# Two encoders in one launch: the last third of a text step's up projection, its gelu and a table load move past the step boundary

### Which function is being tuned?

```python
h = layer_norm(emb_word[input_ids] + emb_pos[:S][None], emb_ln_s, emb_ln_b)
for l in range(4):
    q, k, v = heads(h @ Wq[l] + bq[l]), heads(h @ Wk[l] + bk[l]), heads(h @ Wv[l] + bv[l])
    a = band_attention(q, k, v, mask)          # softmax over keys within +-64 tokens
    h = layer_norm(h + a @ Wo[l] + bo[l], ln1_s[l], ln1_b[l])
    f = gelu(h @ W1[l] + b1[l])                # 192 -> 768, exact gelu
    h = layer_norm(h + f @ W2[l] + b2[l], ln2_s[l], ln2_b[l])
...
h = concatenate([image_tokens, h], axis=1)     # 36 + 128 tokens
h = h + attention(layernorm(h))                # one joint layer, 12 heads
h = h + ffn(layernorm(h))
```

### What does the change do?

The third part of the up projection of pair s-1 no longer ends step s. It stands in step s+1, between the weighing and the value projection. Its gelu and the dummy exponential that loads the table stand in step s+1 too, behind the two copies of what was weighed. On TensorE the turning of groups 4 and 5 and the projection of the last queries and keys change places around the two parts that stay; on ScalarE the copy of group 5 comes ahead of the second gelu. The same work is done.

```diff
@@ ScalarE, step(s)
                 if not first:
                     weighed_out(s - 1, second)
+                if not first and not second:
+                    gelu(s - 2, 2)
+                    a.activation(table[:], ones_row[0:1, 0:1], ACT.Exp)
                 values(s, first)
                 prob(s, 0)
                 prob(s, 1)
...
                 if not first:
                     gelu(s - 1, 0, second)
                 prob_T(s, 4, first)
+                prob_T(s, 5, first)
                 if not first:
                     gelu(s - 1, 1)
-                prob_T(s, 5, first)
-                if not first:
-                    gelu(s - 1, 2)
-                    a.activation(table[:], ones_row[0:1, 0:1], ACT.Exp)
...
             step(STEPS - 1, False, last=True)
             weighed_out(STEPS - 1, False)
+            gelu(STEPS - 2, 2)
+            a.activation(table[:], ones_row[0:1, 0:1], ACT.Exp)
             transposed_attention(STEPS - 1, False)
@@ TensorE, step(s)
                 score(s, 0, first)
                 if y is not None:
                     weigh(y)
+                if z is not None:
+                    mlp_up(z, 2)
                 project_v(s, z is not None)
...
                 if y is not None:
                     mlp_up(y, 0)
+                transpose_probs(s, 4)
                 if not last:
                     project_qk4(s + 1)
-                transpose_probs(s, 4)
+                transpose_probs(s, 5)
                 if y is not None:
                     mlp_up(y, 1)
-                transpose_probs(s, 5)
-                if y is not None:
-                    mlp_up(y, 2)
...
             weigh(STEPS - 1)
+            mlp_up(STEPS - 2, 2)
             for u in range(2):
                 j_transpose(0, u, True)
```

### What does the profiler show before the change?

One profiled execution on the slowest core, in us unless ns is written; L12 is line 12 of the kernel. 1 busy time (PEld: TensorE's weight loads), 2 busy tenths in 40 slices (PEclk: granted clock), 3 DMA queues, 4 the chain that ended last, 5 costly groups with the idle time before them and its releaser, 6 DMA issues.

```text
span 734.0 us, 14962 instructions
## 1 busy us (share of the span) xinstructions
PE 667.9 (91%) x5240; PEld 578.4 (79%) x5240; DVE 457.4 (62%) x1043; ACT 370.9 (51%) x672; POOL 231.1 (31%) x301
## 2 busy tenths in 40 slices
PE   0698999999999999999999878989899999999996
PEld 0476788778877887888788767978799888998995
DVE  2575667666776677666767555365744777677731
ACT  0144654675466546654665441353543656664740
POOL 2553334333343434343434233212211233133100
PEclk9998999999999999999999988886956999999998
DMA  7910010011020011200110002320201011101000
GB/s 135 238 36 1 2 18 8 8 49 39 4 24 0 24 32 43 24 0 8 49 43 5 21 25 63 78 76 22 42 1 21 8 27 21 27 7 27 1 8 15
DMA packets 59197, 23.50 MB, mean 32 GB/s; under 512 B 44983, under 2 KB 58333, under 8 KB 59170
## 3 DMA queue, kind: packets, MB, share of 16 engines
q1 hardware_dynamic: 58786, 22.36, 13.5%
q0 software_dynamic: 384, 0.79, 0.8%
HBM read 18.10 MB, written 5.04 MB: 32 GB/s over the span
## 4 chain that ended last, share of the span: by engine, by line
PE 68%; ACT 14%; DVE 10%; issue 5%; SPq 2%; DMA 1%; POOL 1%; DVEq 0%; ACTq 0%; POOLq 0%
PE banks_m L1361 9%; PE banks_m L1592 5%; PE banks_s L1279 5%; PE banks_m L1351 5%; PE banks_m L1224 4%; PE banks_m L1245 4%; PE banks_s L1571 4%; PE banks_m L1556 4%; PE banks_m L1331 4%; PE banks_m L1262 3%; PE banks_m L1305 3%; PE banks_s L1579 3%; PE banks_s L1288 3%; PE banks_m L1545 2%; PE banks_s L1454 2%
## 5 line engine op out<-in xcount | busy, mean ns | idle before, releaser
L478 POOL TENSOR_TENSOR ps<-ps,mx 128x512 f32<-128x512 f32 x96 | 100.1, 1043 | 210.4 <-DVE mx L880 210.4
L877 DVE TENSOR_TENSOR ps<-banks_s,mask 128x512 f32<-128x512 f32 x96 | 65.4, 682 | 52.2 <-PE banks_s L1279 47.0
L1351 PE MATMUL banks_m<-h1T,w 97*128 97x256 f32 (+1 forms) x384 | 94.1, 389 | 0.8 <-DVE h1T L955 0.8
L650 ACT ACTIVATE pT<-banks_s 128x512 f32<-128x512 f32 x96 | 54.0, 596 | 70.5 <-PE banks_s L1288 70.5
L1351 PEld LDWEIGHTS banks_m<-h1T,w 97*128 97x128 f32 (+1 forms) x384 | 72.3, 195 | 10.7 <-DVE h1T L955 1.0
L741 ACT ACTIVATE ps<-ps 82x492 f32<-82x492 f32 x64 | 39.2, 612 | 80.8 <-DVE ps L1099 80.6
L644 ACT ACTIVATE ps<-ps 128x512 f32<-128x512 f32 x96 | 60.0, 627 | 24.3 <-POOL ps L478 24.2
L1592 PE MATMUL banks_m<-jva,pT 82*82 82x17 f32 x768 | 70.9, 233 | 0.6
L1592 PEld LDWEIGHTS banks_m<-jva,pT 82*82 82x82 f32 x768 | 69.0, 169 | 1.9 <-ACT pT L747 1.9
L1361 PE MATMUL banks_m<-w,f 128*128 128x192 f32 x384 | 68.9, 330 | 0.0
L1288 PE MATMUL banks_s<-ident,ps 128*128 128x128 f32 x384 | 58.0, 282 | 11.1 <-ACT ps L644 11.1
(11 more groups left out here) (148 smaller groups left out, 1250.9 us busy)
## 6 DMA issues: line engine op xcount, KB each, us to landing
w<-in_w SPq DMA_DIRECT2D x8, 576.0 KB, 4.2
ln<-in_ln SPq DMA_DIRECT2D x8, 192.0 KB, 3.0
jw<-in_jw SPq DMA_DIRECT2D x2, 576.0 KB
hid<-joined SPq DMA_DIRECT2D x8, 120.0 KB
q_dram<-qkv SPq DMA_DIRECT2D x8, 120.0 KB
k_dram<-qkv SPq DMA_DIRECT2D x8, 120.0 KB
v_dram<-qkv SPq DMA_DIRECT2D x8, 120.0 KB
hid<-q_dram SPq DMA_DIRECT2D x8, 120.0 KB
```

The lines of the kernel that those rows point to most:

```text
L478: g.tensor_tensor(ps[i][:], ps[i][:], m, ALU.subtract).then_inc(s_centred, 1)
L650: a.activation(pT[i][:].rearrange("p r t -> p (r t)"), turned_bank(i), ACT.Copy).then_inc(s_pT, 1)
L877: v.tensor_tensor(ps[i][:].rearrange("p (u j) t -> p u j t", u=2), score_bank(i).rearrange("p (u j t) -> p u j t", u=2, j=2), m, ALU.add). ...
L1351: i = t.matmul(up_at(y, c)[:, q * 2 * T:(q + 1) * 2 * T], w1[0:kdim(k), k, m * 128:(m + 1) * 128], h1T[0:kdim(k), k, :], start=(k == 0), s ...
```

### What were the times without the change?

| what | value |
|---|---|
| time, median of 3 runs | 733.13 us (730.33 to 733.24) |
| profiled execution, its own time | 735.83 us |
| its span | 734.0 us |
| TensorE matmul busy | 667.9 us (91%) |
| VectorE busy | 457.4 us (62%) |
| ScalarE busy | 370.9 us (51%) |
| GpSimd busy | 231.1 us (31%) |
| mean granted TensorE clock | 0.947 |

### What happened to the run time?

New time over old: 1.0458, so slower.

The kernel after takes 765.9 us (median of 4 runs, 764.61 to 767.11), the kernel before 732.94 us beside it. The ratio is 1.0458, with a 95% interval of 1.0427 to 1.0489: 33.0 us slower. Medians and ranges here hold all runs; ratios and their intervals leave out single slow runs, over 1.5% above the fastest of their kernel (one run in each of two experiments).

The account below looks back on a forecast made before the run. TensorE was taken as nearly full (23.65 of 24.68 us), the chain passing through ScalarE at the step's end and VectorE after turning back. 0.85 + 2.1 = 2.95 us over 14 steps, about +42: 733 + 42 = 775 us, between 758 and 787.

Parts of the forecast that it names:

- The step's end: Step's end up to the scores: gelu 1 out saves about 0.5, query copy about 1.35 later; scores start 0.85 us later.
- The stall: TensorE at the step's end: turning of group 4 waits for exponential 4, ending at 250.91; stalls about 0.75 us.
- what the turning itself adds: TensorE at the step's end: turning group 4 ahead of the projection takes 0.6 us, delaying the query copy further.
- Behind the scores: Behind the weighing: the moved third plus ScalarE's gelu 2, load and dummy exponential cost 2.1 us a step.
- The first term: Behind the weighing on TensorE: the moved third, say 1.75 us, stands in full before value projection and turning back.
- The push: Late exponential 0 puts group 0's turning about 2.55 us later, pushing the attention's turning: 2.1 us, not 1.75.
- The rest of the step gives nothing back: Rest of the step: TensorE works almost without a gap, so nothing is given back.
- The sum: Whole kernel: 0.85 + 2.1 = 2.95 us a step, 14 steps with the moved third, about +42 us.
- The strongest way to the other side: Query copy not held up, scores 0.5 us earlier in 14 steps, third hides in idle: about 726 us; faster 0.04.

### Why was the prediction right, and what was mis-sized?

**The main cause.** The change makes a text step 2.55 us longer, 24.68 to 27.23, by two mechanisms in different places of the step. Over the 13 steps from 2 to 14 that is 33.1 us. The medians differ by 33.0; that the two agree so closely is partly chance, as the rest of the run moved too, in both directions (below, under the sum).

1. *The swap on TensorE.* The turning of probability group 4 now stands ahead of the projection of the last queries and keys. It waits 0.81 us for the exponential of that group, where before the projection filled TensorE, and so ScalarE's copy of these queries (the query copy) starts 1.07 us later. From that copy on the chain to the next scores is ScalarE's. With the swap alone put into the kernel before, a step took 25.74 us, 1.06 more, and the time was 751.17 us. With it alone undone in the kernel after, a step took 26.16 us, 1.07 less, and the time was 755.57 us.
2. *The third behind the weighing.* At the step's end the up projection's last third ran while the scores waited for ScalarE anyway. With half of its matmuls left out there, the step stayed at 24.68 us and TensorE's wait ahead of the scores grew from 0.50 to 1.37. In its new place it stands between the weighing and the turning back, on which VectorE's normalisation and then the attention's turning hang. With the same half left out there a step took 26.36 us, 0.87 less. The old place is not free under every order, though: with the whole third put back there in the kernel after, the swap left as it is, the scores started 1.17 us later and the step took 26.82 us. The way from the scores to the attention's turning grew by 1.91 us in all, 6.09 to 8.00.

Against these stands one gain, the second gelu (gelu 1) out of ScalarE's chain to the scores: 0.50 us, the amount by which the end of the step was shorter than before once the swap was undone. With the small rest of 0.07, the sum is 1.07 - 0.50 + 1.91 + 0.07 = 2.55 us.

**The step's end: right in mechanism, 0.28 us too dear.** The prediction had the scores 0.85 us later: the query copy 1.35 later, less 0.5 for gelu 1. Measured: 0.57, from 1.07 less 0.50. The stall was sized well (0.75 against 0.81). The term that was mis-sized is what the turning itself adds. It was taken as 0.6 us; the projection's weight loads started 0.39 us behind the turning's (242.72, 243.11) and then took 0.74 us instead of 0.84, so it added under 0.3.

**Behind the scores: right, 0.2 us too dear.** The prediction gave the way from the scores to the attention's turning 2.1 us more: 1.75 for TensorE's third, and 0.35 because exponential 0 comes late behind the gelu and the load, and the turning of probability group 0, which stands ahead of the attention's turning on TensorE, pushes it. Measured: 1.91. The first term was right: VectorE's normalisation ended 1.73 us later behind the scores (6.04 to 7.77). The push was mis-sized: the turning of group 0 started 2.42 us later (2.55 forecast), at 255.81, and the attention's followed at once at 256.20, which is 0.18 us behind the point at which the normalisation alone would have let it start (0.05 us behind its end at 255.97, as before). With the matmuls back at the step's end and only gelu 2 and the table load left behind the weighing, exponential 0 still came late, and the attention's turning followed the scores after 6.43 us instead of 6.09. So ScalarE's part costs 0.34 us by itself; with the third in its new place it adds 0.18.

**The rest of the step gives nothing back: right.** From the attention's turning to the next up projection it is 11.24 us against 11.17.

**The sum: about 42 us forecast, 33.0 measured.** The forecast was 14 steps of 2.95 us, about 41. Thirteen of them lie ahead of the last query copy, 38.4 us by the forecast. In the profiled executions that copy comes 35.3 us later (399.61 to 434.94): 33.1 from the 13 steps, 1.1 from one step that took 28.33 us, with a mean granted clock of 0.93 around it, and 1.1 from the step ahead of them, which has the swap but not the moved third. So 3 us of the error lie there. What follows the last query copy, the fourteenth of these steps and the joint layer, took 329.8 us instead of 334.4, where the forecast had 3 us more; its granted clock was 0.91 instead of 0.89. The prediction had assumed no change of the joint layer. In this pair (734.0 and 764.7 us, 30.7 apart) the larger part of the error lies behind the last query copy, and of the 4.6 us gained there 3.2 lie in one stretch of 24 weight loads that ran at a lower granted clock in the kernel before (rows in the last section). The medians are 33.0 apart, so this pair's gain there of 4.6 us is about 2 more than the typical one.

**The strongest way to the other side did not come.** A faster kernel, about 726 us, needed the query copy to come on time and the third to hide in idle time. The copy came 1.07 us late, and the third did not hide: the 0.87 us of it that were left out came off the step in full.

The 1.28 us table load is not the culprit that it looks like. It moved from a place where ScalarE waited for the weighing to one where exponential 0 waits for it; together with gelu 2 that is worth 0.34 us with the third's matmuls put back, and 0.18 with them moved. The Trainium skill, ScalarE: Activation LUTs, section What ACT_TABLE_LOAD costs, states about 1283 ns for the load and about 1380 ns of drain beside it. The first agrees with the trace, 1283 ns in every load. The second does not: the activation behind a load starts 1.30 us after the load's start (253.37, 254.67), and the load starts 0.01 us behind the gelu before it. The measurement decides, and 1.30 us is the price here.

### What carries over to other kernels?

TensorE's 96% of a step did not say what its matmuls cost: half of the third's matmuls were free ahead of a wait for ScalarE and cost their full length behind the weighing, so ask of each place which wait ends last, not how busy the engine is. Before an operation is placed ahead of another in one engine's program, compare when the inputs of both are ready; here filler that was ready (the projection) went behind work that was not (the turning), and a copy on another engine that heads the chain paid for it. Judge such a change by the length of the repeated step, which here was equal to 0.02 us in nearly all steps, and read the rest of the run apart from it.

### What did the runs show of the hardware?

The granted clock differed behind the text steps in kernels whose joint layer is nearly the same program, and the time there went with it. From the last copy of queries to the end it took, with the mean granted clock: in the kernel before 334.4 us (0.89), in the kernel after 329.8 (0.91), with the projection put back ahead of the turning in it 332.1 (0.90), with that swap alone in the kernel before 330.9 (0.90), with half of the third's matmuls left out in the kernel before 337.4 (0.88) and in the kernel after 329.8 (0.91), and with the third's matmuls put back at the step's end in the kernel after 338.2 (0.88). The range of 8 us is as much as a real change.

The stretches of the kernel before, from the last copy of queries to the end and over the joint layer's first 24 projection loads:

```profile
399.60:734.00 334.40, 310.77 (x2484) 277.32 (x2481) 197.91 (x434) 159.34 (x293) 75.69 (x103) 0.89 0.12 27
...
435.95:443.00 7.05, 7.05 (x23) 5.88 (x24) 0.35 (x1) 0.00 (x0) 0.00 (x0) 0.53 0.00 0
```

The same in the kernel after:

```profile
434.90:764.70 329.80, 303.81 (x2480) 271.47 (x2480) 197.96 (x430) 159.19 (x293) 74.41 (x101) 0.91 0.12 28
...
471.00:474.81 3.81, 3.81 (x24) 3.57 (x25) 0.35 (x1) 0.00 (x0) 0.00 (x0) 1.00 0.00 0
```

The same matmuls took 7.05 us with a granted clock of 0.53, nearly all of it at the lower of its two levels (1.2 GHz), and 3.81 us with 1.00, the upper one (2.4 GHz). This one stretch holds 3.2 of the 4.6 us. Ahead of it TensorE had waited 1.98 us for VectorE in both kernels. What sets which stretches run at the lower level is open; it was not tested.
